# A top-k threshold on VectorE: the flag's branch turned round, and the rest of the pair written out in both of its arms

### What is the reference?

```python
scores = jnp.einsum('bhnd,bhmd->bhnm', q, k) * DHEAD ** (-0.5)
kth = jax.lax.top_k(scores, TOPK)[0][..., -1:]          # TOPK = 64
masked = jnp.where(scores >= kth, scores, jnp.finfo(scores.dtype).min)
attn = jax.nn.softmax(masked, axis=-1)
o = jnp.einsum('bhnm,bhmd->bhnd', attn, v)
```

### Which lines change?

`value_load` is called without `min_val` and `max_val`. The condition is turned round: a pair whose flag is not set runs on into the first arm, which hands `kth` on and does the rest of the pair (44 chunks of the first tile, 64 of the second, `prepare`). The other arm, behind it in VectorE's program, searches again and then holds the same instructions once more. The loop over the two tiles of the pair in the search is unrolled. The work and its order are otherwise the same.

```diff
-            def chunk_tops(tile, s, between=lambda c: None):
-
-                wait_alone(dve, scores_kept, tile + 1)
-                for c in range(CHUNKS):
+            def chunk_tops(s, first, end):
+                for c in range(first, end):
                     last = dve.max(top8[s // 2 % 2][:, s % 2, c, :], scores_all[:, s % 4, CHUNK * c:CHUNK * c + CHUNK])
-                    if c < CHUNKS - 1:
-                        between(c)
-                last.then_inc(tops_taken, 1)
+                if end == CHUNKS:
+                    last.then_inc(tops_taken, 1)
...
-            def hand_on(pair, parity):
+            def search_again(parity):
+                for u in range(2):
+                    doubtful_u = dve.value_load(any_doubt[0:1, u:u + 1])
+                    with dve.If(doubtful_u > 0):
+                        count_again(parity, u)
+                        again = dve.value_load(any_above[0:1, 0:1])
+                        with dve.If(again > 0):
+                            correct(parity, u)
+                        with dve.If(again > 1):
+                            rounds_again(parity, u)
+                dve.drain()
+
+            def give_kth(parity):
+                dve.tensor_scalar(steep_kth[parity][:, :], kth[:, :], STEEP, None, ALU.mult)
+                dve.tensor_scalar(minus_max[parity][:, :], extremes[:, :, 0], -SCALE, None,
+                                  ALU.mult).then_inc(kth_ready, 1)
+
+            def load_doubt(pair):
                 after(at["n"])
                 dve.sem_clear(dve_order)
                 at["n"] = 0
                 wait_alone(dve, any_ready, pair + 1)
-                doubtful = dve.value_load(any_doubt[0:1, 2:3], min_val=0, max_val=0x44000000)
-                with dve.If(doubtful > 0):
-                    with dve.Fori(0, 2) as u:
-                        doubtful_u = dve.value_load(any_doubt[0:1, cols(u, 1)], min_val=0, max_val=0x44000000)
-                        with dve.If(doubtful_u > 0):
-                            count_again(parity, u)
-                            again = dve.value_load(any_above[0:1, 0:1], min_val=0, max_val=2)
-                            with dve.If(again > 0):
-                                correct(parity, u)
-                            with dve.If(again > 1):
-                                rounds_again(parity, u)
-                    dve.drain()
-                dve.tensor_scalar(steep_kth[parity][:, :], kth[:, :], STEEP, None, ALU.mult)
-                dve.tensor_scalar(minus_max[parity][:, :], extremes[:, :, 0], -SCALE, None,
-                                  ALU.mult).then_inc(kth_ready, 1)
+                return dve.value_load(any_doubt[0:1, 2:3])
+
+            def hand_on(pair, parity, rest):
+                with dve.If(load_doubt(pair) <= 0):
+                    give_kth(parity)
+                    rest()
+                counted_in_rest = at["n"]
+                with dve.Else():
+                    at["n"] = 0
+                    search_again(parity)
+                    give_kth(parity)
+                    rest()
+                assert at["n"] == counted_in_rest
...
             def pair_step(pair, tile, p, before=True):
...
+                def rest():
+                    chunk_tops(2 * p, 20, CHUNKS)
+                    wait_alone(dve, scores_kept, tile + 2)
+                    chunk_tops(2 * p + 1, 0, CHUNKS)
+                    prepare(pair, top8[p % 2])
+
+                wait_alone(dve, scores_kept, tile + 1)
+                chunk_tops(2 * p, 0, 8)
+                if before:
+                    select(pair - 1, top8[(p - 1) % 2])
+                chunk_tops(2 * p, 8, 20)
+                if before:
+                    hand_on(pair - 1, (p - 1) % 2, rest)
+                else:
+                    rest()
```

More of the change, by code:

```diff
@@ L728, in _ @@
             dve.sem_inc(tops_taken, 3)
-            hand_on(ALL_PAIRS - 1, 1)
+            hand_on(ALL_PAIRS - 1, 1, lambda: None)
             dve.wait_ge(any_ready, ALL_PAIRS)
```

### What did one profiled run look like?

How to read it: one execution, slowest core, us unless ns; L and a number is a source line. 1 busy time by engine, 2 the same in 40 slices (tenths; PEclk the granted TensorE clock), 3 DMA queues, 4 the chain that set the end, 5 groups by cost and what they waited for, 6 DMA issues and landing times. The chain is left out here.

```text
span 5180.4 us, 107503 instructions
## 1 busy us (share of the span) xinstructions
PE 4154.4 (80%) x32161; PEld 2813.4 (54%) x32161; DVE 4323.2 (83%) x25277; ACT 4155.6 (80%) x6082; POOL 1502.3 (29%) x362
## 2 busy tenths in 40 slices
PE   8577677776776667767777767798899999999999
PEld 4344454444554444544454545543567777777776
DVE  4899899998999899989999989631368888888887
ACT  2798799988998788988999989734258888888885
POOL 0344344444444344444444444300100000000000
PEclk9677777777777777777777777799799999999999
DMA  6000000000000000000000000100231101011112
GB/s 212 6 18 16 7 18 17 8 17 6 17 18 7 17 16 8 17 16 7 17 18 8 17 16 9 59 8 6 106 107 34 33 25 35 25 34 25 34 34 93
DMA packets 79550, 154.24 MB, mean 30 GB/s; under 512 B 8120, under 2 KB 49464, under 8 KB 73528
## 3 DMA queue, kind: packets, MB, share of 16 engines
q1 hardware_dynamic: 78904, 146.72, 10.0%
HBM read 99.50 MB, written 47.19 MB: 28 GB/s over the span
## 5 line engine op out<-in xcount | busy, mean ns | idle before, releaser
L542 POOL TENSOR_TENSOR a_probs<-a_scores,a_probs 128x2304 f32<-128x2304 f32 x288 | 1460.4, 5092 | 1729.6 <-ACT a_probs L465 1729.6
L560 DVE MAX8 a_top<-a_scores 128x8 f32<-128x36 f32 x18432 | 1828.2, 176 | 49.1 <-ACT a_scores L449 49.0
L376 PE MATMUL a_ps_t<-ident,a_probs 128*128 128x128 f32 x5184 | 980.3, 327 | 646.7 <-ACT a_probs_t L460 516.6
L376 PEld LDWEIGHTS a_ps_t<-ident,a_probs 128*128 128x128 f32 x5184 | 678.5, 165 | 935.3 <-ACT a_probs_t L460 652.0
L465 ACT ACTIVATE a_probs<-a_scores,a_steep_kth 128x2304 f32<-128x2304 f32 x290 | 641.2, 2211 | 242.7 <-DVE a_minus_max L696 242.7
L1284 DVE TENSOR_SCALAR_CACHE_REDUCE b_soft<-b_ps_s 128x2304 f32<-128x2304 f32 x288 | 735.1, 2552 | 26.6 <-PE b_ps_s L1143 8.9
L460 ACT ACTIVATE a_probs_t<-a_ps_t 128x512 f32<-128x512 f32 (+1 forms) x1440 | 727.5, 545 | 22.9 <-PE a_ps_t L376 7.8
L1159 PE MATMUL b_ps_t<-ident,b_soft 128*128 128x128 f32 x5184 | 728.0, 276 | 1.6 <-ACT b_soft_t L1248 0.6
L1159 PEld LDWEIGHTS b_ps_t<-ident,b_soft 128*128 128x128 f32 x5184 | 578.5, 140 | 170.8 <-issue 60.0
L366 PE MATMUL a_ps_s<-a_k_stack,a_q_ring 128*128 128x512 f32 (+1 forms) x1465 | 652.1, 604 | 14.2 <-ACT a_scores L449 8.9
L453 ACT ACTIVATE a_probs<-a_probs,a_minus_max 128x2304 f32<-128x2304 f32 x288 | 638.0, 2215 | 27.5 <-issue 18.3
(11 more groups left out here) (134 smaller groups left out, 4134.4 us busy)
## 6 DMA issues: line engine op xcount, KB each, us to landing
a_k_stack<-k_parts SPq DMA_DIRECT2D x72, 288.0 KB, 6.1
b_k_stack<-k_parts SPq DMA_DIRECT2D x72, 288.0 KB, 6.1
a_q_ring<-q_parts SPq DMA_DIRECT2D x294, 64.0 KB
b_q_ring<-q_parts SPq DMA_DIRECT2D x294, 64.0 KB
k_parts<-p_high SPq DMA_DIRECT2D x36, 256.0 KB, 2.1
k_parts<-p_rest SPq DMA_DIRECT2D x36, 256.0 KB, 2.1
q_parts<-p_high SPq DMA_DIRECT2D x36, 256.0 KB, 2.0
q_parts<-p_rest SPq DMA_DIRECT2D x36, 256.0 KB, 2.0
```

The costliest lines, as they stand in the source:

```text
L376: last = pe.transpose(ps_t[(NTG * s + g) % 2][:, P * m:P * m + P], probs[s % 2][:, P * (m0 + m):P * (m0 + m) + P], cst["ident"][:, :])
L542: pool.tensor_tensor(probs[u][:, :], scores_all[:, 2 * (p % 2) + u, :], probs[u][:, :], ALU.subtract).then_inc(masked_ready, 1)
L560: last = dve.max(top8[s // 2 % 2][:, s % 2, c, :], scores_all[:, s % 4, CHUNK * c:CHUNK * c + CHUNK])
```

### How fast was the old version?

| | before |
|---|---|
| time, median of 3 runs | 5181.17 us (5180.44 to 5183.78) |
| the profiled execution: time, span | 5182.2 us, 5180.4 us |
| VectorE busy | 4323.2 us (83%) |
| ScalarE busy | 4155.6 us (80%) |
| TensorE busy | 4154.4 us (80%) |
| GpSimd busy | 1502.3 us (29%) |
| `hand_on`'s L695, first and last start | 139.7 us and 3299.4 us |
| full counts (L637) | 19 |

### Faster or slower?

Run time went up by 0.95%.

The changed kernel takes 5232.57 us (median of 4 runs, 5231.91 to 5233.06) against 5182.48 us: 1.0095 of the time before, with a 95% interval of 1.0079 to 1.0111. It is 50 us slower. The profiled execution has a span of 5230.5 us.

What follows compares the result with a forecast made beforehand. The prediction took VectorE, tied with ScalarE, to set the pace of the top-k stage. From 5181 us it took 44 for the flag and 12 for searching pairs and added 26 for the jump: 5151 us, range 5105 to 5220 us.

Steps and rivals of the forecast that it cites:

- could come down to about 20.2 us: Top-k stage: time lost before the hand-on comes off both engines' period until ScalarE's 0.61 us wait is used up.
- The step that failed: Quiet pair's end: the added far jump stalls VectorE 2 us about one time in eight, 0.2 us per pair, 26 us.
- the flag's part: Gap before the hand-on: without bounds checks and the taken branch, 0.35 us goes in some 125 quiet pairs, 44 us.
- The searching pairs: Pairs that search: waits before the full count and the correction shrink without checks and loop over u, about 12 us.
- the way to the other side: Quiet pair's jump stalls in one pair of three or more: 120 us against 56 gained, about 5245 us; slower given 0.23.

### Why was the prediction wrong?

The prediction gave 5151 us, and 5220 us at most; it forecast faster, and the kernel became slower, 5232.57 us. It said that VectorE and ScalarE set the pace of the top-k stage together and that a quiet pair, one whose flag is not set, could come down to about 20.2 us. That held: without a stall it takes 20.1 us.

**The step that failed: "the target of this forward jump is mostly fetched already and that one jump in eight or so stalls for 2 us".** The price was right, the share was not. Leaving the loop's turns out, 89 of the 118 quiet pairs stall, three in four, and one stall takes 1.9 us. (The turns are the places where VectorE goes back to the top of the loop over the unrolled pairs.) This is the cause of the slowdown: at the end of a quiet pair VectorE jumps over 225 to 229 instructions that it never runs, and in most pairs the code behind them hasn't been fetched. With the rest of the pair written once, behind both arms, and the jump 111 instructions long, all else of the change kept, no quiet pair stalls by it and the kernel takes 5096.77 us: the second copy costs 136 us. The number of stalls follows the jump's length: with the search as a loop, which makes the jump about 183 instructions long, 43 of the 118 starts stall; with up to 229 instructions in the changed kernel, 89; with 128 drains that never run added to the second arm, about 356 instructions, all 118. The lengths are counted from the program. The same places of the unrolled loop stall in every iteration, 13 of 17 in the changed kernel and 6 of 17 with the search as a loop, so the position in the program decides, and not chance. A stall goes with 1.59 us more per pair (21.68 against 20.09 us, means), so 89 of them make 142 us, where the prediction had 26.

The fetches themselves stand in the profile. The other queue of instructions moves 272 packets in every run; this one changes with VectorE's program (packets, MB, share), first before, then after:

```profile
q14 instruction: 374, 3.06, 0.2%
```

```profile
q14 instruction: 556, 4.55, 0.3%
```

That is 182 packets more, of 8.2 KB each (4.55 MB / 556). It moves 422 packets with the rest written once, 501 with the search as a loop and 601 with the drains. In one of the stalls VectorE's last work before the jump ends at 1502.68 us and its next begins at 1504.54 us. The jump itself, L700, stands behind that work in the program but runs ahead of its end, at 1501.6 us:

```profile
L700 DVEq COMPARE_BRANCH  x1: 47/47/47, 1501.6 to 1501.6; - x1
```

The DMA from 1502.4 to 1504.5 us holds one packet of this queue and nothing else, in the fourth of 40 slices, at 1502.6 us:

```profile
DMA  0005000000000000000000000000000000000000
...
q14 instruction: 1, 0.01, 1.3%
```

All 89 stalls go like this: a packet starts 0.6 to 1.3 us behind the jump, and VectorE goes on 3.0 us behind it in the mean (2.7 to 3.3 us). So a block is fetched on demand in about 3.0 us, of which VectorE's last work hides about 1.1 us and 1.9 us are seen. A second packet follows within 1 us of the restart in each of them. In 28 of the 29 starts that don't stall a packet starts behind the jump too, but VectorE doesn't wait for it.

If a block holds n instructions, the running one and the next are there, and a jump reaches over d, then (2n - d)/n of all positions escape. The shares that escaped, 29 of 118 with d = 229 and 75 of 118 with d = 183, give n = 131 and 134 (229/1.754, 183/1.364), and with d = 356 none can escape, which is what the run showed. They rest on only 17 places of the loop, so a few per cent off is no surprise; I estimate n = 128 from them. The Trainium skill (Runtime: NRT & Kernel Launch, Instruction fetch mechanics) says that an engine holds two blocks of code, and that a taken branch whose target is in neither makes it fetch one before it can go on. The traces agree with the rule. Its size of a block, 16 KiB or 256 instructions, does not fit here: by it a target 229 instructions on would always lie in the running block or the next, and by its 64 bytes an instruction the 8.2 KB of a packet hold 128. The measurement decides.

**What the flag's part gains was set too low.** The prediction took 0.35 us from the gap before the hand-on in each quiet pair, 44 us, because the load itself would stay. The gap went nearly altogether: of 94.4 us of idle time in the 125 quiet pairs 5.9 us are left. Taking only the bounds off the kernel before gained 52 us, and there the gap's median fell from 0.83 to 0.46 us. The rest can't be put down to running on into the arm alone: with the second copy gone and that arm kept, the median is 0.29 us. The load costs nothing where it is done before the chunks end. In one quiet pair of the changed kernel the load (L697) and its branch, at 1490.5 us, run while the chunks' L558 occupy the engine until 1490.70 us, and the first instruction of the hand-on (L688) starts at 1490.64 us:

```profile
L697 DVEq TENSOR_LOAD <-a_any_doubt x1: 303/303/303, 1490.2 to 1490.2; - x1
```

Before, two instructions that check the bounds stood between the load and the branch, and the hand-on (L695) came half a microsecond behind the start of the branch, at 1514.65 us:

```profile
L683 DVEq TENSOR_LOAD <-a_any_doubt x1: 300/300/300, 1513.5 to 1513.5; - x1
L683 DVEq FUSED_REGOPS  x1: 190/190/190, 1513.8 to 1513.8; - x1
L683 DVEq SEQ_ASSERT  x1: 23/23/23, 1514.0 to 1514.0; - x1
```

```profile
L684 DVEq COMPARE_BRANCH  x1: 72/72/72, 1514.1 to 1514.1; - x1
```

**The searching pairs gained more than forecast.** They were put at 12 us, from the waits before the full count and before the correction, and gave 27.7 us. The wait before the full count fell by 15.1 us (39.4 to 24.3). The other part was left out: the wait before the hand-on in these 17 pairs, which fell by 12.6 us (32.9 to 20.3). Taking off the bounds alone gave 20.8 of the 27.7 us.

**The loop's turn was left out.** It idled VectorE some 2.7 us before and 5.3 to 5.6 us in six of its seven turns now: together 35.9 against 19.1 us, and the seven pairs take 174.0 us against 161.6. With the search as a loop, and so the shorter jump, these turns idle 3.0 to 3.3 us, and the pairs take 160.3 us. So the long jump makes the difference; one small jump and one large one stand in a row there, and that two fetches follow each other is a guess.

The prediction named as the way to the other side that one pair in three or more might stall, with 5245 us. That is what happened, with more stalls and a larger gain of the flag's part than it counted.

The sum as measured: quiet pairs +76.2 us (172.3 us more idle time at their ends, 88.5 us less before the hand-ons, 7.6 us less elsewhere), searching pairs -27.7 us, together +48.5 us.

### What carries over to other kernels?

Code that an engine jumps over isn't free when it is long: a copy written out to save a branch of half a microsecond made the engine idle for 1.9 us in three pairs out of four, and cost the kernel 136 us. Keep the common path's jumps short (over 111 instructions none stalled here, over 183 one in three did), or put the rare arm where the common path needs no jump over it, and count what lies between a branch and its target before you unroll or duplicate. Load flags without bounds where the value is safe by itself: here that alone gave 1%.

### What did the runs show of the hardware?

- A forward jump on VectorE over 111 instructions cost 0.35 us in the open; over 183, 229 and 356 instructions the start behind it idled either at most 0.5 us or 1.7 to 2.2 us, with nine starts of 0.6 to 0.9 us between, and the share of the dear ones grew (36%, 75%, 100%).
- From such a jump to the first instruction behind it VectorE's sequencer took 3.0 us in the mean of 89 stalls; 1.1 us of that passed behind work that was already given to the engine.
- Instruction packets on VectorE's instruction queue are 8.2 KB each, and the blocks that fit the shares hold about 128 instructions.
- A load of one flag with bounds costs about 0.3 to 0.4 us more than one without: 0.83 against 0.46 us before the hand-on with nothing else changed, and 0.79 us before against 0.51 us in the changed kernel where the flag of the full count is loaded.
- The 1.9 us stall of one engine cost the pair 1.6 us and not all of itself: some 0.2 us of that time is a wait for ScalarE where there is no stall. What takes the last 0.1 us is open.
